# New instruction orders for a two-half attention and feed-forward kernel, and other dummy products at its front

### Which function is being tuned?

```python
# x: (4, 1024, 256); 16 heads of 16; all float32
x = x + layernorm(attn(layernorm(x)))
x = x + layernorm(ffn(layernorm(x)))

def attn(inputs):
    q = einsum('bsd,hde->bhse', inputs, W_q) + b_q      # k and v alike
    scores = where(causal, einsum('bhse,bhte->bhst', q, k) / sqrt(16), -inf)
    wv = einsum('bhst,bhte->bshe', softmax(scores), v).reshape(4, 1024, 256)
    return wv @ W_o.T + b_o

def ffn(x):                                             # w_*: int32, -127..127
    gate = x @ (w_gate / 127).T                         # hidden size 768
    up = x @ (w_up / 127).T
    return (silu(gate) * up) @ (w_down / 127).T
```

### What does the change do?

The list of planned durations gets two new numbers (1100 for a feed-forward weight load's time on the wire, where it was 900; 1950 ns for the output product, where it was 1650) and a table `HELD` that could delay a task, and which is empty. `URGENCY` is replaced as a whole, so every engine's order is another. On ScalarE one instruction is added ahead of its orders: it rounds the identity matrix to float32r, into `wv_a`, which is unused until the output product. TensorE's dummy products at the front are no longer 8 in float32 on four quarters of the rows, but 16 in float32r on two halves of the rows, of falling width, and they wait for that rounding. The semaphore `ones_done`, which nobody used, becomes `rounded`.

```diff
--- before.py
+++ after.py
@@ -271,7 +271,7 @@
         add(("late", n), "sync", 560, ("KQ_p2", 0, 1, 1), ("late", n - 1) if n else None, wire=wire)
     for n in range(len(W_PIECES)):
         add(("w_load", n), "sync", 520, ("V_out", 0), ("KQ", 0, 1), ("T", 1, 1), ("w_split", 2), ("w_load", n - 1) if n else None, W_BEHIND.get(n),
-            wire=900)
+            wire=1100)
     for n in range(2 * 3):
         loads = [("w_load", i) for i, piece in enumerate(W_PIECES) if piece[0] == n // 2]
         add(("w_conv", n), "scalar", 735, *loads, ("V_out", 1), ("KQ_p2", 1, 1, 1), ("w_conv", n - 1) if n else None)
@@ -288,7 +288,7 @@
             add(("wvt", X, k), "tensor", 320, ("norm_out", X, (k + 1) * GROUPS // DT - 1))
             add(("wvt_out", X, k), "scalar", 360, ("wvt", X, k), ("attn", was) if X else None, ("small",))
             add(("wvt_low", X, k), "vector", 370, ("wvt_out", X, k))
-        add(("attn", X), "tensor", 1650, *[("wvt_low", X, k) for k in range(DT)], ("bo_lo",), ("wo_lo",))
+        add(("attn", X), "tensor", 1950, *[("wvt_low", X, k) for k in range(DT)], ("bo_lo",), ("wo_lo",))
         for k, source in (("ln2", "attn"), ("ln3", "ln2_norm" if last else "ln2_add"), ("ln4", "down2")):
             for i in range(QT):
                 src = (source, X, i) if k == "ln3" else (down_piece(X, -1) if k == "ln4" else (source, X))
@@ -403,7 +403,7 @@
         for f in follow[k]:
             missing[f] -= 1
             if not missing[f]:
-                ready[f] = max(landed[d] if lands(d, f) else ended[d] + hop(d, f) for d in t[f][2])
+                ready[f] = max(landed[d] if lands(d, f) else ended[d] + hop(d, f) for d in t[f][2]) + HELD.get(f, 0)
         clear[engine] = ended[k]
         orders[engine].append(k)
         if k[0] in RING:
@@ -427,27 +427,27 @@
 
 W_BEHIND = {}
 
+HELD = {}
+
 URGENCY = {
-    ('w_split', 2): 42736, ('stack', 0, 0, 0, 0, 5): 467, ('stack', 0, 0, 1, 1, 3): 883, ('KQ_p1', 0, 1, 0): 22034, ('KQ_p2', 0, 1,
-    0): -17941, ('stack', 0, 1, 0, 0, 5): 467, ('stack', 0, 1, 0, 1, 2): -3325, ('V', 0): 27922, ('ln1_norm', 1, 0): 32688,
-    ('ln1_scale', 1, 1): 16970, ('ln1_norm', 1, 1): 7108, ('T_hi', 1, 1): 5890, ('own_hi', 1, 1): 2729, ('own_lo', 1, 1): 7631,
-    ('KQ', 1, 0): 7615, ('stack', 1, 0, 0, 0, 5): -4169, ('stack', 1, 0, 0, 1, 0): 43684, ('stack', 1, 0, 0, 1, 1): -5582, ('stack',
-    1, 0, 0, 1, 2): -3957, ('KQ_raw', 1, 1, 0): 8023, ('KQ_p1', 1, 1, 0): -33090, ('KQ_p0', 1, 1, 1): 7192, ('KQ_raw', 1, 1, 1):
-    10085, ('stack', 1, 1, 0, 0, 3): -28898, ('stack', 1, 1, 0, 0, 5): -47247, ('stack', 1, 1, 0, 1, 0): 16160, ('V', 1): 26234,
-    ('max0_read', 0, 4, 0): -13661, ('max0', 0, 7, 0): -121501, ('max0', 0, 8, 0): -115845, ('max0_read', 0, 15, 1): -11229,
-    ('max1', 1, 3, 1): -45785, ('max1', 1, 4, 1): -11620, ('max1_read', 1, 5, 0): 6718, ('max1', 1, 6, 0): -15603, ('max1', 1, 7,
-    0): -34083, ('max1_read', 1, 8, 1): -18353, ('max1', 1, 9, 0): -848, ('max1', 1, 10, 1): -2193, ('max1_read', 1, 11, 0): -22563,
-    ('max1', 1, 12, 0): 20179, ('max1', 1, 13, 0): -4123, ('max1', 1, 14, 1): -1954, ('max1', 1, 15, 1): 18157, ('shift', 0, 0):
-    4538, ('turn', 0, 1): 58687, ('turn_out', 0, 2): 13214, ('turn_out', 0, 3): -2186, ('turn_out', 0, 4): 9227, ('turn', 1, 0):
-    -155, ('turn_out', 1, 1): 5639, ('turn', 1, 3): 23375, ('st', 0, 0, 'A', 2): 15860, ('st', 0, 1, 'A', 0): 3943, ('st', 0, 1,
-    'A', 3): -29711, ('st', 0, 2, 'A', 1): 7856, ('st', 0, 3, 'A', 2): -22790, ('st', 1, 0, 'A', 0): -1543, ('st', 1, 0, 'C0', 0):
-    -44990, ('st', 1, 0, 'A', 3): -2934, ('st', 1, 0, 'C0', 2): -30249, ('st', 1, 0, 'C1', 2): 1154, ('st', 1, 0, 'C1', 3): 1168,
-    ('st', 1, 1, 'A', 0): 1649, ('st', 1, 1, 'A', 1): 1793, ('st', 1, 1, 'C1', 0): 2985, ('st', 1, 1, 'C0', 3): 10150, ('st', 1, 1,
-    'C1', 3): 21629, ('st', 1, 2, 'C0', 1): 4337, ('st', 1, 2, 'C0', 2): -16986, ('table',): 25399, ('pv', 0, 1, 'B'): 17328, ('pv',
-    0, 2, 'A'): -44935, ('pv', 1, 0, 'B'): 16565, ('pv', 1, 1, 'A'): 26827, ('pv', 1, 2, 'A'): 16918, ('pv', 1, 2, 'C0'): -3353,
-    ('pv', 1, 2, 'C1'): -29794, ('norm', 1, 0): -25069, ('norm', 1, 1): 3821, ('late', 0): 36836, ('late', 1): 21920, ('late', 2):
-    -2365, ('w_load', 0): 48988, ('w_load', 5): 77857, ('w_load', 6): 31571, ('w_conv', 4): -17122, ('w_square', 4): -28671,
-    ('wide_mark',): 27010, ('wide',): -34544, ('ln3_norm', 1, 0): -1382, ('hid_lo', 1, 2): -52196,
+    ('KQ_p2', 0, 0, 1): -6562, ('KQ', 0, 1): -84367, ('KQ_p2', 0, 1, 0): 1985, ('KQ_p1', 0, 1, 1): -19242, ('stack', 0, 1, 1, 0, 4):
+    -58345, ('stack', 0, 1, 1, 1, 4): 2793, ('ln1_stat', 1, 0): -24126, ('ln1_stat', 1, 1): 5695, ('own_hi', 1, 0): 7848, ('own_lo',
+    1, 0): 70253, ('own_hi', 1, 1): 63393, ('own_lo', 1, 1): 8793, ('KQ_rest', 1, 0, 0): -46487, ('stack', 1, 0, 0, 0, 5): -40493,
+    ('stack', 1, 0, 0, 1, 1): -37268, ('KQ_p2', 1, 1, 1): 4334, ('stack', 1, 1, 0, 0, 0): -41259, ('stack', 1, 1, 0, 1, 0): -34357,
+    ('stack', 1, 1, 1, 1, 3): -12447, ('stack', 1, 1, 2, 1, 5): -39908, ('V', 1): 21853, ('bo_lo',): 29871, ('max0_read', 0, 7, 1):
+    -7738, ('max0_read', 0, 9, 1): 76404, ('max0', 0, 13, 1): 24693, ('max1', 1, 2, 0): -9317, ('max1', 1, 3, 0): -5507, ('max1', 1,
+    4, 1): -43431, ('max1_read', 1, 7, 0): -37984, ('max1', 1, 8, 0): -30658, ('max1', 1, 10, 1): -3935, ('max1', 1, 11, 0): -18725,
+    ('max1', 1, 13, 0): -4128, ('max1', 1, 14, 1): -140, ('max1', 1, 15, 0): -5500, ('shift', 0, 0): -36456, ('turn_out', 0, 1):
+    7356, ('turn_out', 0, 2): 29656, ('turn_out', 0, 4): 9086, ('turn', 1, 0): 5594, ('turn', 1, 1): -9465, ('turn', 1, 2): -27677,
+    ('turn', 1, 3): 1503, ('turn_out', 1, 3): 4954, ('turn_out', 1, 7): 8107, ('exp', 0, 0, 'A', 0): -36708, ('st', 0, 2, 'A', 2):
+    -50928, ('st', 0, 3, 'A', 1): 16778, ('st', 1, 0, 'A', 0): 58949, ('st', 1, 0, 'C0', 1): -77550, ('st', 1, 0, 'C0', 2): -14415,
+    ('st', 1, 0, 'C1', 3): -31073, ('st', 1, 1, 'A', 2): -10820, ('st', 1, 1, 'B', 0): -24069, ('st', 1, 2, 'C1', 1): -6621, ('st',
+    1, 2, 'B', 0): 9920, ('exp', 1, 3, 'C1', 3): -2369, ('mask', 0, 0, 'A'): -4336, ('pv', 0, 1, 'B'): 8913, ('pv', 0, 2, 'A'):
+    6674, ('pv', 1, 0, 'B'): -169590, ('pv', 1, 1, 'C0'): -7427, ('pv', 1, 1, 'C1'): -36664, ('pv', 1, 2, 'B'): -91127, ('pv', 1, 2,
+    'C0'): -129466, ('pv', 1, 2, 'C1'): -98817, ('norm', 0, 1): 18180, ('pv_out', 0, 3): 49350, ('norm', 0, 3): -6119, ('norm', 1,
+    0): -101064, ('late', 2): 1870, ('w_load', 3): -21355, ('w_load', 4): -13117, ('w_load', 8): -29203, ('w_conv', 2): 6020,
+    ('w_conv', 3): 36056, ('w_square', 5): -18597, ('wvt', 0, 1): -49593, ('attn', 0): -27077, ('prod', 0, 0): 34245, ('ln2_norm',
+    1, 1): 46112, ('ln3_stat', 1, 1): 46643, ('hid_lo', 1, 2): -11184,
 }
 
 
@@ -607,7 +607,7 @@
         bo_loaded = sem("bo_loaded")
         wo_loaded = sem("wo_loaded")
         flag_copied = sem("flag_copied")
-        ones_done = sem("ones_done")
+        rounded = sem("rounded")
         wo_high = sem("wo_high")
         wo_low = sem("wo_low")
         wv_high = sem("wv_high")
@@ -1055,6 +1055,8 @@
 
         @block.scalar
         def _(act):
+            act.wait_ge(consts_made, 2)
+            nc.scalar.activation(wv_a[:, 0, 0:P], ident[:], ACT.Copy).then_inc(rounded, 1)
             for task in ORDERS["scalar"]:
                 kind, *a = task
                 if kind == "w_high":
@@ -1261,12 +1263,13 @@
             pe.wait_ge(consts_made, 1)
             keep_busy(WARM_UP)
             pe.wait_ge(consts_made, 4)
-            for width in (BANK, BANK // 2):
-                for n in range(P // 32):
-                    rows = slice(32 * n, 32 * n + 32)
-                    nc.tensor.matmul(psum[:, n, 0:width].rearrange("p (a n) -> p a n", n=P), ident[rows],
-                                     ident[rows].rearrange("p (a n) -> p a n", a=1).broadcast_to([32, width // P, P]),
-                                     start=True, stop=True, tile_position=(32 * n, 0))
+            pe.wait_ge(rounded, 1)
+            for at, width in enumerate((BANK, BANK, BANK // 2, BANK // 2, BANK // 4, BANK // 4, BANK // 8, BANK // 8)):
+                for n in range(2):
+                    rows, cols = slice(64 * n, 64 * n + 64), min(width, P)
+                    nc.tensor.matmul(psum[:, 2 * (at % 2) + n, 0:width].rearrange("p (a n) -> p a n", n=cols), wv_a[rows, 0, 0:P],
+                                     wv_a[rows, 0, 0:cols].rearrange("p (a n) -> p a n", a=1).broadcast_to([64, width // cols, cols]),
+                                     start=True, stop=True, tile_position=(64 * n, 0))
             for task in ORDERS["tensor"]:
                 kind, *a = task
                 if kind == "wide":
```

### What did one profiled run look like?

How to read it: one execution, slowest core, us unless ns; L and a number is a source line. 1 busy time by engine, 2 the same in 40 slices (tenths; PEclk the granted TensorE clock), 3 DMA queues, 4 the chain that set the end, 5 groups by cost and what they waited for, 6 DMA issues and landing times. The chain is left out here.

```text
span 125.7 us, 3258 instructions; the slowest of 8 cores (123.6 to 125.7 us)
## 1 busy us (share of the span) xinstructions
PE 110.0 (88%) x1038; PEld 76.7 (61%) x1038; DVE 90.4 (72%) x259; ACT 82.5 (66%) x169; POOL 64.9 (52%) x167
## 2 busy tenths in 40 slices
PE   1988971999998989999999999999999699999930
PEld 0447960759665636657455555535766399999920
DVE  2749984636779999898897987793073579737872
ACT  4037764062899695999999978587789613946500
POOL 7506889576769785472330251082075516470660
PEclk9999997569999999999999999999999999999995
DMA  4981479975354642894000000000000000000022
GB/s 108 192 266 50 134 228 240 267 236 138 101 150 108 165 129 73 190 277 106 6 0 1 5 1 0 6 0 1 8 0 0 0 5 3 0 5 0 3 89 83
DMA packets 9808, 10.61 MB, mean 84 GB/s; under 512 B 1567, under 2 KB 8318, under 8 KB 9790
## 3 DMA queue, kind: packets, MB, share of 16 engines
q1 hardware_dynamic: 9406, 9.59, 28.9%
q0 software_dynamic: 384, 0.79, 2.0%
HBM read 4.99 MB, written 0.52 MB: 44 GB/s over the span
## 5 line engine op out<-in xcount | busy, mean ns | idle before, releaser
L947 DVE CUSTOM_DVE_ANT_0 junk<-psum,mask 128x256 bf16<-128x256 f32 (+1 forms) x64 | 49.5, 816 | 10.5 <-PE psum L1316 9.4
L1114 ACT ACTIVATE probs<-psum 128x512 f32<-128x512 f32 x64 | 34.1, 610 | 5.2 <-PE psum L1336 5.0
L1316 PE MATMUL psum<-k_stack,q_stack 96*128 96x512 bf16 (+1 forms) x96 | 24.9, 357 | 4.1 <-DMA q_stack<-part_q 3.3
L1336 PE MATMUL psum<-q_stack,k_stack 99*128 99x256 bf16 (+3 forms) x192 | 23.3, 247 | 0.7 <-DVE row_max L947 0.2
L1336 PEld LDWEIGHTS psum<-q_stack,k_stack 99*128 99x128 bf16 x192 | 14.8, 97 | 9.1 <-ACT probs L1114 2.6
L784 POOL TENSOR_TENSOR rstd<-moments,neg_half 128x1 f32<-128x1 f32 (+1 forms) x16 | 10.2, 640 | 16.8 <-DVE moments L883 16.6
L1358 PE MATMUL psum<-probs,v_all 128*32 128x256 f32 (+2 forms) x320 | 16.9, 340 | 0.8 <-POOL probs L848 0.7
L1316 PEld LDWEIGHTS psum<-k_stack,q_stack 96*128 96x128 bf16 x96 | 7.7, 100 | 10.6 <-DVE hid_b L916 3.5
L1358 PEld LDWEIGHTS psum<-probs,v_all 128*32 128x32 f32 x320 | 9.4, 109 | 7.4 <-issue 3.8
L832 POOL CAST max_part<-row_max 128x4 bf16<-128x4 f32 (+2 forms) x14 | 2.6, 188 | 20.8 <-DVE row_max L947 20.8
L848 POOL TENSOR_SCALAR_AFFINE_SELECT probs<-probs 128x256 f32<-128x256 f32 x24 | 9.2, 416 | 5.2 <-ACT probs L1114 4.3
(11 more groups left out here) (148 smaller groups left out, 226.7 us busy)
## 6 DMA issues: line engine op xcount, KB each, us to landing
k_stack<-part_k SPq DMA_DIRECT2D x24, 128.0 KB, 2.9
x_in<-in_x_keys SPq DMA_DIRECT2D x4, 256.0 KB, 4.8
q_stack<-part_q POOLq DMA_DIRECT2D x12, 64.0 KB, 2.9
w_int<-in_wg SPq DMA_DIRECT2D x4, 192.0 KB, 3.9
w_int<-in_wu SPq DMA_DIRECT2D x4, 192.0 KB, 3.5
q_stack<-part_q SPq DMA_DIRECT2D x12, 64.0 KB, 2.0
w_int<-in_wd SPq DMA_DIRECT2D x4, 192.0 KB, 4.0
x<-in_x_own SPq DMA_DIRECT2D x2, 256.0 KB, 6.1
```

The source lines that it names most:

```text
L947: nc.vector.tensor_tensor_reduce(out=junk[:, at % 2, 0:n], in0=scores, in1=mask[:, S - n:], scale=1.0, scalar=MASKED, op0=ALU.add, op1=ALU ...
L1114: nc.scalar.activation(prob_unit(X, g, q, hh)[:, 0:columns(X, q)], banks("st", *a)[0][:, 0:columns(X, q)], ACT.Exp, scale=HD ** -0.5)\
L1316: ins = nc.tensor.matmul(bank[half][:, 0:width], q_stack[0:TERM_ROWS, X, h, t * P:(t + 1) * P], k_stack[0:TERM_ROWS, half, h, 0:width], st ...
L1336: ins = nc.tensor.matmul(to[:, at:at + n], k_stack[0:SCORE_ROWS, j // KT, g * GROUP + h, (j % KT) * P:(j % KT + 1) * P], q_stack[0:SCORE_R ...
```

### How fast was the old version?

| | before |
|---|---|
| time, median of 3 runs | 128.16 us (126.5 to 128.78) |
| profiled execution: its time, and the span of its slowest core | 127.42 us, 125.7 us |
| spans of the eight cores | 123.6 to 125.7 us |
| mean granted clock of the cores | 0.960 to 0.995 |
| busy: PE, DVE, ACT, POOL | 88%, 72%, 66%, 52% |

### What happened to the run time?

Run time went up by 2.3%.

The changed kernel takes 130.28 us (median of 10 runs, 129.76 to 136.39) beside 127.72 us of the kernel before in the same runs: a ratio of 1.023, with a 95% interval of 1.018 to 1.029. It is slower by 2.3%, where 0.5% faster was forecast.

The account below looks back on a forecast made before the run. Bound by chains between engines in the first 32 us and by TensorE from about 40 us; small gains and an end that may win or lose half a microsecond sum to -0.6 us: 127.5 us, range 125.2 to 129.6.

Parts of the forecast that it names:

- An order can only win where an engine stands idle: Attention stretch: TensorE is busy 9.9 of every 10 us, so a new order can win only at idle engines.
- the moved products gain 0 to 0.5 us there: Attention stretch: the moved products fill a TensorE that is full already, for a gain of 0 to 0.5 us.
- The low clock between 20 and 28 us mostly stays: 17 to 32 us: gap before the stacks and most of the low clock expected to stay; worth up to 2 us.
- The longer planned time of the output product removes misjudged waits: Behind the output product: a longer planned time removes a misjudged wait or two, a gain of 0.2 to 0.6 us.
- The dummies end a microsecond earlier and aren't on the path: Front: dummies end about a microsecond earlier, but the first projection waits for ScalarE; gain 0.0 to 0.2 us.
- The strongest way to the other side: Second-half products held back to a gapless end, wait for the stacks about a microsecond longer at half clock: 130.8 us.
- slower by over 2%: Whole kernel: the forecast's outcome of a time more than 2% slower than before, chance 0.11.

### Why was the prediction wrong?

The main cause of the measured 2.3% (130.28 us beside 127.72) is the new orders, not the dummy products. With the new dummies and the old orders the kernel took 128.19 us beside 128.18, a ratio of 1.001 with an interval that ends at 0.8%. With the new orders and the old dummies it was slower by 1.4% (0.3 to 2.5%) on one chip, and with one place of the output product's order put back besides, by 2.4% (1.5 to 3.2%) on another. The orders act in two ways.

The first is a stretch from about 36 us on in which TensorE runs at half its clock, up to 10 us long. That it costs time is shown by an experiment: with 18 dummy products in TensorE's gaps ahead of and within that stretch, and nothing else changed, 3 of 80 cores were at a mean clock of 0.955 or less, where it was 45 of 80 in the changed kernel, and the kernel was slower than before by 1.7% (0.6 to 2.8%) in a first look and by 1.1% (0.6 to 1.5%) in a longer one, where the changed kernel was slower by 2.3% and, on another chip, by 2.7% (2.2 to 3.3%). The filled kernel and the changed one were not timed on one chip.

The second is a cost at equal clock: cores with a mean clock of 0.97 to 0.985 span 124.24 us before (mean of 90 cores) and 125.47 us after (22 cores), 1.2 us more; 28 cores with the new orders and the old dummies are at 125.50 us. At 0.956 to 0.97 it is 0.7 us more, from 125.14 (75 cores) to 125.87 us (11 cores). Over all cores the mean span rose by 2.1 us, from 124.6 (192 cores) to 126.7 us (80 cores), so by estimate some 1.2 us of that is the equal-clock cost and some 0.9 us the clock. The time is that of the slowest of eight cores, and with 45 of 80 cores at a clock of 0.955 or less (mean span 127.6 us), each of the ten executions counted here has at least two of them, and one of them is the slowest.

Point by point:

- An order can only win where an engine stands idle, and TensorE is full in the attention stretch, busy 9.9 of every 10 us, so the moved products gain 0 to 0.5 us there. This is the step that failed, and with it the sign. The 9.9 was read from 80 to 90 us; from 36 to 46 us TensorE was busy for 8.86 us on that same core (6) and for 8.90 on core 3, paced by VectorE's row maxima, which had VectorE busy for 9.97. It also left out that an order can lose in a place that was good. Before, the shifted scores began at 32.2 us and the first value product came at 36.7 us (core 3); after, they began at 33.9 and 44.1 us, TensorE had more waits ahead of 36 us, and its clock was 0.51 from 36 to 46 us. In place of a gain the new orders cost 1.2 us at equal clock, and the low clock besides.
- The low clock between 20 and 28 us mostly stays: read rightly for some cores, as four of eight had it after and seven before, but the forecast took the clock as something that this one gap decides. The new half-speed stretch came 16 us later, on core 3 behind waits of only 0.2 to 0.6 us. With a clock of 0.51 from 36 to 46 us that core ended 63 products there, against 108 before.
- The longer planned time of the output product removes misjudged waits, a gain of 0.2 to 0.6 us: not seen. From the first to the second output product it is 11.7 to 12.0 us with the new orders and the old dummies, against 11.4 us before (core 3). Putting the order of that stretch back took 0.2 us off it (core 4, one execution of each) and nothing measurable off the time.
- The dummies end a microsecond earlier and aren't on the path, 0 to 0.2 us: right that they give nothing. They end 0.5 us earlier (at 6.45 in place of 6.93 us on core 6), as 16 products in the trace as before, but narrower ones. With them alone, the transposes stepped by 0.23 us in place of 0.13 on six of eight cores, and the first projection started 0.4 us later, at 9.2 us, but the kernel took the same time within 0.8%.
- The strongest way to the other side, 130.8 us, by second-half products held back into a stretch without gaps and a longer wait for the stacks: near in time (130.28 us), by luck in part, as only half of its mechanism came. A value product was indeed held back into a stretch with fewer gaps. But it was the first half's first one that moved most, by 5.3 us in the median of the cores with the new orders and the old dummies, all of them at full clock there, and by 6.7 us after the change. The wait for the stacks didn't grow: it is 2.4 us before and after in the median of the cores. The low clock of its own that followed was not in it, and slower by over 2%, which got a chance of 0.11, is what was measured, though the interval (1.8 to 2.9%) begins under 2%.

Which of the moved tasks opens the waits ahead of 36 us is not shown: no run put the first value product or the shifted scores back alone, so their part in the fall of the clock is read from the traces and from the effect of the filler. How the 1.2 us at equal clock divide among places is open too. The last row maximum is 1.9 us later with the new orders and the old dummies (86.2 against 84.3 us, median of the cores), while the 33rd of the 64 maxima, at 42.4 in place of 43.1 us, is 0.7 us earlier. That fits with work moved out of a stretch with gaps into one without, and no run isolated it. Open as well is whether the new dummies make the low stretch more frequent: 45 of 80 cores with them, 12 of 48 with the new orders and the old ones, but 10 and 7 of 16 on one and the same chip.

### What carries over to other kernels?

Before moving work (here the value product) away from a stretch in which TensorE waits on another engine, look at what TensorE is left with there: the loss may be its clock in the next 10 us, and not the gap itself. Compare the count of instructions and the granted clock per stretch on every core and not the busy share, which was 9.59 of 10 us in the half-speed stretch. And with a time set by the slowest of eight cores, a stretch that turned slow on half of the cores (45 of 80) was in the slowest core of each of ten executions, if its mean clock tells it rightly; a few dummy products in the gaps brought the loss from 2.3% down to 1.7% in one look and to 1.1% in a longer one.

### What did the hardware show that was not expected?

- TensorE's granted clock fell from 2.4 to 1.2 GHz on five of eight cores without a pause of more than about a microsecond: from 32 to 36 us it was busy for 3.17 us on core 3 and 2.67 us on core 0, where the clock fell, and for 3.60 us on core 6 of the same execution, where it stayed full. The longest wait up to the fall was 0.62 us on core 3; on core 0 the clock fell within a wait of 0.97 us. No simple bound follows: core 0 of the kernel before had a wait of 1.12 us up to 39.7 us, in a stretch from 36 to 40 us with 2.56 us of work, and kept its full clock. First core 0 of the changed kernel, then of the kernel before:

```profile
36.27 1.01 PE L1339 MATMUL psum<-q_stack,k_stack 99*128 99x256 bf16 x6 [0.97 <-DVE row_max L947]
```

```profile
39.73 0.38 PE L1336 MATMUL psum<-q_stack,k_stack 99*128 99x256 bf16 x3 [1.12 <-DVE row_max L947]
```

  The Trainium skill ("TensorE: Matmul & The Clock Gate", section "A second HAM failure mode: psum-queue depth-cycling") tells of another kernel, with 512-column bf16 products, in which frequent short idles between groups of products make the clock swing between its two levels; by that page, the trace of core 3 agrees, with waits of 0.39, 0.22 and 0.62 us up to the fall.
- Cores of one execution differ. Here is core 0 of the changed kernel again:

```profile
core 0: us, PE busy (x) PEld busy (x) DVE busy (x) ACT busy (x) POOL busy (x), PEclk, DMA share, GB/s
...
32.00:36.00 4.00, 2.67 (x16) 1.10 (x13) 4.00 (x18) 3.78 (x10) 3.82 (x6) 0.94 0.54 150
36.00:40.00 4.00, 3.73 (x22) 2.38 (x23) 2.91 (x13) 2.17 (x4) 3.44 (x10) 0.50 0.53 144
```

  It had no low clock between 20 and 28 us, as cores 3, 5 and 7, and cores 2, 4 and 6 had it there and not at 36 us; core 1 had both. In another profiled execution of the same kernel one core had neither. So the same program loses its clock in one place, in the other, in both or in neither, by core and by run.
- When TensorE reaches full speed at the start varied by more than the dummies did: with the same old dummy products a 128-column transpose pass stepped by 0.13 us on all eight cores in an execution of the kernel before, and by 0.19 to 0.23 us on five of eight in one with the new orders, whose other three cores had 0.13 to 0.15. In the profile the granted clock reads 1.00 over the first 10 us in both, so at the front only the durations show it. The same page of the Trainium skill (section "What's actually happening") says that the number of slow products at the start varies from run to run of one kernel; the trace agrees in so far as the eight cores of the second execution, which run one program, differ.
